# A column maximum by transpose and matmul in place of a GpSimd reduction, and matmuls moved within TensorE's queue

### Which function is being tuned?

```python
def layer0(x, adj):                       # six heads of 64
    h = relu(layernorm(x))
    q, k, v = heads(h @ Wq + bq), heads(h @ Wk + bk), heads(h @ Wv + bv)
    p = softmax(q @ k.T / 8 + where(adj, 0, -9e15))
    return x + (p @ v) @ Wf + bf

def layer1(x, adj):                       # twelve heads of 32
    f = relu(layernorm(x))
    h = f @ W                             # per head
    s, d = tanh(h) @ w_src, tanh(h) @ w_dst
    a = leaky_relu(s + d.T, 0.2)          # per head, 256 x 256
    a = softmax(where(adj, a, -999))
    o = elu(a @ h + b)
    g = sigmoid(f @ Hw.T + Hb)
    return x + g * o + (1 - g) * f
```

### What was edited?

The maximum over partitions no longer runs on GpSimd. In step 4 TensorE transposes `dmax2` (widened to 128 columns, the rest zero) into a bank, VectorE takes the row maximum and writes it onto the diagonal of a 24-column tile, and TensorE multiplies that tile with a matrix of ones, which puts the maxima in every partition of another bank. VectorE reads them there for `e_in`. The banks 5 to 7 are dealt out anew with these two uses among them.

The second part moves `s_rows` within TensorE's queue, in four places: behind the transposes at the top of the iteration, behind the projection of each slot, behind `context` in the steps, and behind the first part of the output projection. Each now stands directly ahead of a `gather`.

```diff
+TOP_STEP = PREPARE + 1
...
     for s in range(STEPS):
+        layer1 += [("dT", 0)] * (s == TOP_STEP)
         layer1 += [("h", t) for t in at(H_STEPS, s)] + [("gate", t) for t in at(GATE_STEPS, s)]
+        layer1 += [("top", 0)] * (s == TOP_STEP)
...
-        if p2 is not None:
-            s_rows(EARLY + 1, p2)
         if p0 is not None:
             for c in range(KC):
...
                     last = nc.tensor.transpose(o[:, seg(t)], hn[:, t, seg(c)], ident[:, :])
                 last.then_inc(use0.sem, 1)
         if p2 is not None:
+            s_rows(EARLY + 1, p2)
             gather(EARLY, p2)
         for slot in range(SLOTS):
             n = EARLY + 1 + slot
-            if p2 is not None and n + 1 < UNITS:
-                s_rows(n + 1, p2)
             if p0 is not None:
...
+            if p2 is not None and n + 1 < UNITS:
+                s_rows(n + 1, p2)
             if p2 is not None and n < UNITS:
                 gather(n, p2)
...
         for s in range(STEPS):
             if p0 is not None and s % 2 == 0 and s // 2 < HEADS2:
                 scores(s // 2)
+            if p1 is not None and s == TOP_STEP:
+                if used_before(p1, "dT", 0):
+                    pe.wait_ge(*reader_done(p1, "dT", 0))
+                pe.wait_ge(dm_done.sem, dm_done.upto(p1, 1))
+                nc.tensor.transpose(bank_of("dT", 0)[:, 0:P], dmax2[:, :], ident[:, :]).then_inc(use1.sem, 1)
...
+            if p1 is not None and s == TOP_STEP:
+                if used_before(p1, "top", 0):
+                    pe.wait_ge(*reader_done(p1, "top", 0))
+                pe.wait_ge(diag_done.sem, diag_done.upto(p1, 1))
+                nc.tensor.matmul(bank_of("top", 0)[:, 0:2 * AH], ones[:, :], top_diag[:, :],
+                                 start=True, stop=True).then_inc(use1.sem, 1)
...
+            if p0 is not None and s % 2 == 1 and 0 <= s - 3 < UNITS:
+                context((s - 3) // 2)
             if p1 is not None and 0 <= s - FIRST < EARLY:
                 s_rows(s - FIRST, p1)
-            if p0 is not None and s % 2 == 1 and 0 <= s - 3 < UNITS:
-                context((s - 3) // 2)
             if p1 is not None and 0 <= s - FIRST - 1 < EARLY - 1:
                 gather(s - FIRST - 1, p1)
...
-        if p1 is not None:
-            s_rows(EARLY, p1)
         if p0 is not None:
...
                 output(t, range(KC - 1))
         if p1 is not None:
+            s_rows(EARLY, p1)
             gather(EARLY - 1, p1)
...
+            if p1 is not None and s == TOP_STEP:
+                dve.wait_ge(use1.sem, use1.upto(p1, filled("dT", 0)))
+                chain_d1.link(dve, nc.vector.tensor_reduce(top_c[:, :], bank_of("dT", 0)[:, 0:P], AX.X, ALU.max), p1)
+                nc.vector.tensor_scalar(top_diag[:, :], ident[:, 0:2 * AH], top_c[:, 0:1], None,
+                                        ALU.mult).then_inc(diag_done.sem, 1)
...
-                dve.wait_ge(dmax_done.sem, dmax_done.upto(p1, 1))
+                dve.wait_ge(use1.sem, use1.upto(p1, filled("top", 0)))
...
-            if p1 is not None and s == PREPARE:
-                pool.wait_ge(dm_done.sem, dm_done.upto(p1, 1))
-                settle(pool)
-                nc.gpsimd.partition_all_reduce(dmax[:, :], dmax2[:, :], P, bass.bass_isa.ReduceOp.max).then_inc(dmax_done.sem, 1)
```

More of the change, by code:

```diff
@@ L194, in graph_layers @@
     sd = sb("sd", [P, T, 2 * AH])
-    dmax2, dmax = sb("dmax2", [P, 2 * AH]), sb("dmax", [P, 2 * AH])
+    dmax2, top_c, top_diag, ones = sb("dmax2", [P, P]), sb("top_c", [P, 1]), sb("top_diag", [P, 2 * AH]), sb("ones", [P, P])
     s_rest = sb("s_rest", [P, T, AH])
@@ L247, in graph_layers @@
     th_done, h1_done, gl_done, gate_done = sig("th_done", T), sig("h1_done", T), sig("gl_done", T), sig("gate_done", T)
-    tw_done, sd_done, dm_done, dmax_done = sig("tw_done", T), sig("sd_done", T), sig("dm_done", 1), sig("dmax_done", 1)
+    tw_done, sd_done, dm_done, diag_done = sig("tw_done", T), sig("sd_done", T), sig("dm_done", 1), sig("diag_done", 1)
     parts_done, sT_done = sig("parts_done", 1), sig("sT_done", 1)
@@ L272, in read @@
             "E": (lo2_done, k + 1), "h": (h1_done, k + 1), "gate": (gl_done, k + 1), "sT": (sT_done, 1),
+            "dT": (diag_done, 1), "top": (ein_done, 1),
             "SR": (m_done, k + 1), "acc": (acc_out, 2 * T),
@@ L562, in vector_body @@
         d4 = d_of.rearrange(by_graph, c=2)
-        D4 = dmax[:, :].rearrange("p (g h) -> p g h", g=2).unsqueeze(2).broadcast_to([P, 2, 2, AH])
+        D4 = bank_of("top", 0)[:, 0:2 * AH].rearrange("p (g h) -> p g h", g=2).unsqueeze(2).broadcast_to([P, 2, 2, AH])
         if pn is not None:
@@ L725, in vector_body @@
                 dve.wait_ge(sd_done.sem, sd_done.upto(p1, T))
-                nc.vector.tensor_tensor(dmax2[:, :].rearrange("p (g h) -> p g h", g=2), d4[:, :, 0, :],
+                nc.vector.tensor_tensor(dmax2[:, 0:2 * AH].rearrange("p (g h) -> p g h", g=2), d4[:, :, 0, :],
                                         d4[:, :, 1, :], ALU.max).then_inc(dm_done.sem, 1)
@@ L1103, in _ @@
             nc.gpsimd.memset(sT[:, :], 0.0).then_inc(set_up, 1)
-            pool.wait_ge(set_up, 4)
+            nc.gpsimd.memset(dmax2[:, :], 0.0).then_inc(set_up, 1)
+            nc.gpsimd.memset(ones[:, :], 1.0).then_inc(set_up, 1)
+            pool.wait_ge(set_up, 6)
             nc.gpsimd.affine_select(out=ident[:, :], in_=ident[:, :], compare_op=ALU.not_equal, fill=1.0, base=0,
                                     pattern=[[-1, P]], channel_multiplier=1).then_inc(set_up, 1)
-            pool.wait_ge(set_up, 5)
+            pool.wait_ge(set_up, 7)
             nc.gpsimd.tensor_copy(ident_b[:, :], ident[:, :]).then_inc(set_up, 1)
-            pool.wait_ge(set_up, 6)
+            pool.wait_ge(set_up, 8)
             pool.nop().then_inc(consts.sem, 1)
@@ L1114, in _ @@
                                         base=-AH * j, pattern=[[-1, AH], [0, P]], channel_multiplier=1).then_inc(set_up, 1)
-                pool.wait_ge(set_up, 7 + j)
+                pool.wait_ge(set_up, 9 + j)
             pool.wait_ge(rows_in.sem, 16 * 8)
```

### What does the profiler show before the change?

One profiled execution on the slowest core, in us unless ns is written; L12 is line 12 of the kernel. 1 busy time (PEld: TensorE's weight loads), 2 busy tenths in 40 slices (PEclk: granted clock), 3 DMA queues, 4 the chain that ended last, 5 costly groups with the idle time before them and its releaser, 6 DMA issues.

```text
span 1839.6 us, 34873 instructions
## 1 busy us (share of the span) xinstructions
PE 1407.6 (77%) x11824; PEld 1120.1 (61%) x11872; DVE 1226.3 (67%) x3016; ACT 914.0 (50%) x2183; POOL 724.4 (39%) x813
## 2 busy tenths in 40 slices
PE   5696878779696796878779687886969779596644
PEld 4484746657485674746657475764847557374544
DVE  3356757668675675757668675776767677676747
ACT  3555363645536365463645636355563636536231
POOL 4033434435243353524335343343524335343434
PEclk9897989979798997989989898898989889898866
DMA  4000100001000010100001000010100001000000
GB/s 138 1 24 1 39 4 12 30 1 40 0 29 11 0 40 0 40 0 20 20 0 40 0 29 11 0 40 0 40 0 20 20 0 40 0 20 1 1 18 18
DMA packets 37644, 34.27 MB, mean 19 GB/s; under 512 B 18400, under 2 KB 37600, under 8 KB 37600
## 3 DMA queue, kind: packets, MB, share of 16 engines
q1 hardware_dynamic: 37600, 33.71, 5.9%
HBM read 21.12 MB, written 12.58 MB: 18 GB/s over the span
## 4 chain that ended last, share of the span: by engine, by line
issue 49%; POOL 22%; PE 12%; DVE 9%; ACT 5%; POOLq 1%; DMA 1%; SPq 0%; ACTq 0%; DVEq 0%
DVE Mp L583 3%; POOL part L939 3%; POOL X L1003 2%; POOL G L1011 2%; POOL hy L994 2%; POOL h L968 2%; PE bank L338 2%; POOL xb L974 2%; PE bank L339 2%; ACT probs L871 2%; PE bank L340 2%; POOL h L945 2%; POOL G L1021 2%; POOL G L1020 1%; PE bank L442 1%
## 5 line engine op out<-in xcount | busy, mean ns | idle before, releaser
L583 DVE SCALAR_TENSOR_TENSOR Mp<-bank,d_neg,adj_n 128x256 bf16<-128x256 f32 x768 | 317.3, 476 | 38.8 <-PE bank L358 38.6
L442 PE MATMUL bank<-probsT,v_sb 128*64 128x256 f32 x768 | 140.0, 499 | 188.0 <-ACT probsT L892 188.0
L871 ACT ACTIVATE probs<-bank,nmax 128x256 f32<-128x256 f32 x384 | 176.7, 473 | 120.9 <-DVE nmax L704 120.6
L1003 POOL TENSOR_TENSOR X<-G,X 128x792 bf16<-128x792 f32 x64 | 109.3, 1708 | 303.2 <-ACT X L901 303.2
L704 DVE TENSOR_REDUCE nmax<-bank 128x2 f32<-128x512 f32 x192 | 123.4, 685 | 123.0 <-PE bank L411 122.9
L442 PEld LDWEIGHTS bank<-probsT,v_sb 128*64 128x64 f32 x768 | 57.9, 169 | 237.2 <-ACT probsT L892 204.0
L389 PEld LDWEIGHTS bank<-X,Mp 128*128 128x128 bf16 x4608 | 181.0, 105 | 30.5 <-issue 16.0
L389 PE MATMUL bank<-X,Mp 128*128 128x66 bf16 x4608 | 194.8, 204 | 4.4 <-DVE Mp L583 4.4
L358 PE MATMUL bank<-sT,sel 128*128 128x256 bf16 x384 | 79.6, 291 | 144.8 <-DVE Mp L583 125.3
L939 POOL TENSOR_TENSOR part<-part 128x198 f32<-128x198 f32 x128 | 75.8, 613 | 214.1 <-DVE part L604 214.1
L907 ACT ACTIVATE X<-G 128x792 bf16<-128x792 f32 x64 | 55.2, 863 | 173.2 <-POOL G L1011 173.2
(11 more groups left out here) (142 smaller groups left out, 4047.0 us busy)
## 6 DMA issues: line engine op xcount, KB each, us to landing
x_sb<-in_x SPq DMA_DIRECT2D x16, 768.0 KB, 4.7
out<-hy SPq DMA_DIRECT2D x32, 384.0 KB, 2.4
adj_u<-in_adj SPq DMA_DIRECT2D x16, 128.0 KB, 4.5
adjT_u<-in_adjT SPq DMA_DIRECT2D x16, 128.0 KB, 2.5
y<-in_Wq SPq DMA_DIRECT2D x1, 576.0 KB, 5.9
hr<-in_Wk SPq DMA_DIRECT2D x1, 576.0 KB, 9.4
hy<-in_Wv SPq DMA_DIRECT2D x1, 576.0 KB, 9.4
gl<-in_Wf SPq DMA_DIRECT2D x1, 576.0 KB, 10.3
```

What stands on the lines that cost most here:

```text
L442: last = nc.tensor.matmul(ctx[side * HD:(side + 1) * HD, g * NODES:(g + 1) * NODES], v_sb[:, 2 * g + k, head * HD:(head + 1) * HD], probsT ...
L583: last = nc.vector.scalar_tensor_tensor(Mp[:, n % 2, k, j, :], o[:, k * NODES:(k + 1) * NODES], d_neg[:, t, head + k:head + k + 1], adj_n[ ...
L871: nc.scalar.activation(probs[:, n % 4, q, :], o[:, q * NODES:(q + 1) * NODES], ACT.Exp, bias=nmax[:, n % 4, q:q + 1], accum_out=rsum[:, n ...
L1003: nc.gpsimd.tensor_tensor(X[:, t, 2, :, :, :].rearrange(f3), G[:, t % 2, :, :, :].rearrange(f3), X[:, t, 1, :, :, :].rearrange(f3), ALU.su ...
```

### How long did it take before?

| what | before |
|---|---|
| measured time, median of 3 (lowest to highest) | 1846.22 us (1845.89 to 1853.79) |
| the profiled execution, its time | 1841.43 us |
| its span | 1839.6 us |
| TensorE matmul busy | 1407.6 us (77%) |
| VectorE busy | 1226.3 us (67%) |
| ScalarE busy | 914.0 us (50%) |
| GpSimd busy | 724.4 us (39%) |
| mean granted TensorE clock | 0.89 |

### What was expected?

TensorE bounds most of the iteration, but at the change the core waits on one chain. About 7 us plus 2 us, together about 9 of 109.2 us, in 15 to 16 iterations is some 140 us: 1706 us, range 1665 to 1758.

### Faster or slower?

Change in run time: -9.6%.

The changed kernel takes 1672.40 us, the median of four runs (1668.51 to 1673.12), against 1847.49 us for the kernel before in the same comparison. The ratio is 0.9042, with a 95% interval of 0.9016 to 0.9068.

What follows compares the result with a forecast made beforehand.

Steps and rivals of the forecast that it cites:

- GpSimd's idle time read as part of the reduction: Before the first G: GpSimd's 7.38 us idle is the reduction's tail, so ScalarE resumes about 7 us earlier without it.
- The size of that term: TensorE's wait for the score copies: 8.99 us shrinks to 1.5 to 2, saving about 7 us an iteration.
- half a microsecond for the clock: TensorE's stretch granted at 0.73: a clock that falls less saves perhaps half a microsecond more an iteration.
- The maximum's earlier arrival: The replacement queues behind score maxima and a gate projection; the maximum arrives at about 1013.5, some 2.4 us earlier.
- The moved row broadcasts: TensorE works independently while VectorE finishes the masks; of 7.4 us of waits an iteration, 2 us are counted as saved.
- the wait of 2.04 us ahead of the transposes: TensorE's wait for the masks ahead of the transposes, 2.04 us an iteration, should go altogether.
- the count of iterations: The saving of about 9 us was taken in 15 to 16 iterations, some 140 us.
- The rest mostly moves: Broadcast waits other than the 2.04 us, of 7.4 us an iteration, mostly move, because a broadcast still needs the same bank.
- The way to a slower kernel: TensorE's new in-order waits and later masks outweigh the gain: 2 us more an iteration, about 1878 us; slower 0.03.

### Why was the prediction right, and which term was too small?

The forecast was 1706 us, with a range of 1665 to 1758; the kernel takes 1672.40 us, near the fast end of the range. The main cause of the gain is that GpSimd no longer has to change over to a partition reduction and back in every iteration: with the maximum by transpose and product alone, and the row broadcasts in their old places, the kernel takes 1724.67 us, 119.9 us less than the kernel before, of some 175 us in all.

- **GpSimd's idle time read as part of the reduction: right.** The prediction took the 7.38 us in which GpSimd sat idle behind the reduction, with no wait shown, as a cost of the reduction. When the reduction was put back into the changed kernel with its result unused, the first factor G again started 14.5 us after the maximum over the tiles (6.0 us without it), TensorE again waited 10.02 us for the score copies, and the kernel took 1782.16 us. The record of the reduction is 0.43 us long. A second one directly behind the first showed 0.50 us and put G off by 0.4 us in the mean (14.2 us after the maximum over the tiles, 13.8 with one), so the time goes to the change of GpSimd's program: over the iterations of the runs with a reduction, 5.8 to 6.5 us from the maximum to the first reduction, and 6.7 to 7.8 us from the end of the last one to G. The traces have records named MODIFY_POOL_CONFIG at just these two points, directly ahead of the reduction and directly behind it, with the line of G; the changed kernel has none there. The Trainium skill, GPSIMD Engine Reference, section Instruction dispatch, says that the first call into a freshly loaded GpSimd kernel pays about 6 us for loading code, with no instruction for it in the profile. The way in agrees: the reduction starts 5.5 to 6.0 us after the last such record ahead of it; the way back, 6.7 to 7.8 us, is longer.
- **The size of that term: right.** The prediction counted about 7 us an iteration and half a microsecond for the clock; 119.9 us over 16 pairs are 7.5 us: with the maximum alone TensorE's idle time fell by 98.8 us (432.0 to 333.2) and its busy time by 18.6 us, at a mean clock of 0.935 instead of 0.890. That is 6.2 and 1.2 us a pair as recorded, so the wait was put a little high and the clock a little low, and the two errors cancel in the sum. In the kernel with the whole change, TensorE's wait for the score copies was to shrink from 8.99 to 1.5 to 2 us and is 2.37 us.
- **The maximum's earlier arrival: right in size, and worth little.** It was put 2.4 us earlier and comes 2.9 us earlier (VectorE reads it 3.85 us after the start of the maximum over the tiles, 6.77 us before). With the early arrival, but GpSimd still doing a reduction for nobody, the kernel took 1782.16 us; with the reduction on the path and the same row broadcasts it took 1787.59 us. The 5.4 us between them are within the intervals of both.
- **The moved row broadcasts: mechanism right, term too small.** The prediction counted 2 us an iteration, the wait of 2.04 us ahead of the transposes. Alone they bring 57.0 us, 3.6 us for each pair, and on top of the new maximum 52.3 us (1724.67 less 1672.40), 3.3 us. This term, the half microsecond for the clock that the sum of about 9 us left out, and the count of iterations, 15 to 16 where 16 fits, about make up the 34 us between forecast and time.
- **Where that term comes from: mostly waits, as counted, and a part of clock that was not counted.** The prediction summed waits alone for the broadcasts. Moved into the kernel before, they cut TensorE's idle time by 46.8 us (432.0 to 385.2) and its busy time by 8.1 us (1407.6 to 1399.5); on top of the new maximum, idle time fell by 29.4 us (333.2 to 303.8) and busy time by 22.8 us (1389.0 to 1366.2), for the same work. Missing matmul records make up to some 10 us of these falls in busy time uncertain, by estimate, but most of the gain is idle time either way: 1.8 to 2.9 us a pair.
- **The clock shows in one step of that term.** With the other three broadcasts moved, and only the one ahead of the transposes put back, the kernel takes 1720.07 us, 47.7 us more. There TensorE's idle time is about the same (300.5 and 303.8 us), and its busy time for the same work is 1417.8 us instead of 1366.2. The granted clock from the transposes on is 0.58 and 0.82 in the stretches looked at, and 1.00 in the changed kernel. This does not make that place the carrier of the term: with the new maximum and all four in their old places the same 2 us wait stood ahead of the transposes, which took over 2 us in three of 14 iterations instead of seven, and the mean clock was 0.935. The gain of a place depends on the others, the run that moves this one first is missing, and why the clock is withheld there was not tried.
- **"The rest mostly moves": right in the sum, and half for another reason.** The other three places took 69.4 us of waits for the masks off TensorE and gained 4.6 us. About half of the waits did move: TensorE's idle time fell by 32.7 us only (333.2 to 300.5). The other half was lost to the clock: its busy time rose by 28.8 us (1389.0 to 1417.8) at a mean clock of 0.910 instead of 0.935.
- **The way to a slower kernel did not come about.** The new waits of TensorE on VectorE cost little: VectorE reads the product 0.41 us after TensorE began it, and the transpose and the product are 0.33 and 0.37 us.

### What carries over to other kernels?

An operation's record can be a small part of what it costs its engine: 0.43 us of reduction held GpSimd for about 13.5 us, half of it behind the record as idle time that nothing releases, and giving the work to engines with some 1.2 us of small operations in all was worth 120 us. Idle time with no releaser on both sides of a rare kind of instruction is best charged to that instruction, and putting the instruction back with its result unused tells its hold on the engine from its latency. When instructions are reordered within TensorE's queue, sum the idle time and the busy time apart: here 69 us fewer waits in three places were worth 5 us, and a fourth move on top of them, with nearly unchanged idle time and some 40 to 52 us less busy time, was worth 48 us. What a place is worth, measured with the others moved, need not be what it is worth alone.

### What did the runs show of the hardware that was not expected?

- A partition reduction on GpSimd between ordinary operations costs 5.8 to 6.5 us ahead of it and 6.7 to 7.8 us behind it, whatever the next operation waits for: 7.0 us in the mean where its factors came after the reduction (1.7 us in the iteration shown), 7.2 us where they were there before it. Records named MODIFY_POOL_CONFIG stand at the start of both stretches. Two reductions in a row pay this once.
- TensorE's granted clock, which moves between 1.2 and 2.4 GHz, made up nearly all of the net gain of one move, that of the broadcast ahead of the transposes with the other three moved already. The stretch from the transposes on was granted 0.58 in an iteration where a wait of 2.06 us stood ahead of them, though TensorE was busy all through that stretch, and 1.00 in the changed kernel; in the next iteration of the same run, with 2.07 us ahead, the twelve transposes took 1.54 us, so the loss isn't in every iteration. With the new maximum and all four broadcasts in their old places, the stretch behind a wait of 2.07 us was granted 1.00.
